# A decoder layer's last attention group: output products in earlier slots, two tiles summed ahead of the others

## The diff under test

The products of tile 0 with heads 0 and 1 are made in slots 12 and 14 of the last group, into the bank PG. After the slots, tiles 0 and 1 get all four heads ahead of tiles 2 and 3; the transposes of tiles 0 and 1 stand ahead of the last head of tiles 2 and 3. VectorE makes the low half of batch 1's last head ahead of the norm of tiles 0 and 1, and adds the first two biases of expert 0 ahead of the routing.

```diff
+WO_LAST = (12, 14)
...
             o_low_half(0)
-            wo_add(KVH - 1, 0, fbank[0])
+            wo_add(KVH - 1, 0)
             wo_add(KVH - 1, 1, fbank[1])
             dve.wait_ge(S["wo_add"], 4 * KVH - 2)
             stats(2)
+            o_low_half(1)
             apply_norm(2)
-            o_low_half(1)
             xT_low(2)
...
+            dve.wait_ge(S["ld_be"], 16)
+            bias(0, 0, 0, first=True)
+            bias(0, 0, 1, first=True)
             dve.wait_ge(S["const_ready"], 4 + NE)
...
             for u in range(2):
                 for t in range(TT):
-                    bias(0, u, t, first=True)
+                    if u or t > 1:
+                        bias(0, u, t, first=True)
...
                     if t == 0 and h == 0:
                         pe.wait_ge(S["b_split"], g + 1)
+                        pe.wait_ge(S["o_lo"], 4 * g + (2 if len(heads) > 1 else 1))
+                    if t == 0 and h == 1:
                         pe.wait_ge(S["o_lo"], 4 * g + 2)
...
                     values(g, s, first)
+                if final and s in WO_LAST:
+                    if s == WO_LAST[0]:
+                        pe.wait_ge(S["wo_add"], 4 * g)
+                    wo_job(g, 0, heads=(WO_LAST.index(s),))
...
             pe.wait_ge(S["exp_done"], END - 1)
-            for t in (0, 1):
-                wo_job(KVH - 1, t, fbank[t], (0, 1))
+            wo_job(KVH - 1, 1, fbank[1], (0, 1))
             values(KVH, 2)
             values(KVH, 3)
+            for t in (0, 1):
+                wo_job(KVH - 1, t, (PG, fbank[1])[t], (2,))
+            for t in (0, 1):
+                wo_job(KVH - 1, t, (PG, fbank[1])[t], (3,))
+            values(KVH, 4)
+            values(KVH, 5)
             pe.wait_ge(S["exp_done"], END)
             for t in (2, 3):
-                wo_job(KVH - 1, t, fbank[t], (0, 1))
-            for h in (2, 3):
-                for t in (0, 1):
-                    wo_job(KVH - 1, t, fbank[t], (h,))
-            values(KVH, 4)
-            values(KVH, 5)
-            for t in (2, 3):
-                wo_job(KVH - 1, t, fbank[t], (2,))
+                wo_job(KVH - 1, t, fbank[t], (0, 1, 2))
+            xT_transpose(2)
             pe.wait_ge(S["o_lo"], 4 * KVH + 1)
             for t in (2, 3):
                 wo_job(KVH - 1, t, fbank[t], (3,))
-            xT_transpose(2)
```

More of the change, by code:

```diff
@@ L1044, in _, with bias @@
             xT_low(3)
+            def bias(ep, u, t, first=False):
+                J = 8 * ep + 4 * u + t
+                dve.wait_ge(S["f_mm"], J + 1)
+                if not (first and u == 0 and t < 2):
+                    dve.wait_ge(S["relu_done"], J - 1)
+                dve.tensor_tensor(zb[t % 2], fbank[t], be_s[:, 2 * ep + u, :], ALU.add).then_inc(S["z_done"], 1)
+            dve.wait_ge(S["ld_be"], 16)
+            bias(0, 0, 0, first=True)
+            bias(0, 0, 1, first=True)
             dve.wait_ge(S["const_ready"], 4 + NE)
@@ L1066, in _ @@
             dve.tensor_tensor(wsel[:, :, :], wsel[:, :, :], wtmp[:, :, :], ALU.add).then_inc(S["lg_w"], 1)
[L1067 to L1074, removed]
             def gather(J, t):
```

## The computation

```python
x = layernorm(x + mamba_scan(x))                 # (2, 256, 512)
x = layernorm(x + cross_attention(x, context))   # 32 query heads, 8 key/value heads of 128
x = layernorm(x + experts(x))                    # 8 experts, the 2 best by logits, mean of relu
...
out = softmax(q @ k.T * scale) @ v               # keys: context (512) and x itself (256)
return out.reshape(bsz, q_len, HEADS * HEAD_DIM) @ Wo
...
logits = x @ W_gate + b_gate
_, top_idx = top_k(logits, 2)
y_all = relu(einsum('bsd,edh->bseh', x, W_e) + b_e)
return take_along_axis(y_all, top_idx[..., None], axis=2).mean(axis=2)
```

## The kernel as it stood

| what | before |
|---|---|
| median of 3 runs | 810.66 us (810.35 to 811.58) |
| the profiled execution, its time / span in the trace | 813.08 us / 811.3 us |
| TensorE busy | 733.5 us, 90% |
| VectorE busy | 598.1 us, 74% |
| ScalarE / GpSimd busy | 473.6 us, 58% / 393.5 us, 48% |
| chain that ended last | TensorE 50%, VectorE 29% of the span |

### One profiled run, no edit

One profiled execution on the slowest core, in us unless ns is written; L12 is line 12 of the kernel. 1 busy time (PEld: TensorE's weight loads), 2 busy tenths in 40 slices (PEclk: granted clock), 3 DMA queues, 4 the chain that ended last, 5 costly groups with the idle time before them and its releaser, 6 DMA issues.

```text
span 811.3 us, 15392 instructions
## 1 busy us (share of the span) xinstructions
PE 733.5 (90%) x5448; PEld 451.9 (56%) x5448; DVE 598.1 (74%) x997; ACT 473.6 (58%) x1054; POOL 393.5 (48%) x347
## 2 busy tenths in 40 slices
PE   4469888889998899999999799999999998889995
PEld 2136444454455566765766575766766666554442
DVE  4988999994337876777876766876877868457665
ACT  4875687664546775675774665764855756223221
POOL 2799999945213524315324305323341354048881
PEclk8788999999999999999999999999999999999999
DMA  7802542115355797786886956886985987811311
GB/s 230 351 1 47 157 83 44 36 27 140 43 143 144 131 170 157 143 167 127 155 163 120 171 106 124 164 166 108 188 148 106 185 163 131 175 53 57 100 52 52
DMA packets 246459, 101.92 MB, mean 126 GB/s; under 512 B 230049, under 2 KB 230113, under 8 KB 245489
## 3 DMA queue, kind: packets, MB, share of 16 engines
q1 hardware_dynamic: 244432, 100.76, 58.8%
q10 hardware_dynamic: 1952, 0.19, 0.2%
HBM read 43.18 MB, written 1.11 MB: 55 GB/s over the span
## 4 chain that ended last, share of the span: by engine, by line
PE 50%; DVE 29%; issue 9%; ACT 6%; POOL 3%; DMA 1%; ACTq 1%; DVEq 0%; POOLq 0%
PE SR L1428 9%; PE POG L1279 9%; PE POG L1320 8%; DVE SR L870 7%; DVE mx L983 6%; PE POG L1256 5%; PE SR L1294 5%; PE SR L1130 4%; PE SR L1299 3%; PE POG L1130 3%; DVE RA L963 2%; DVE negb L994 2%; PE SR L1265 2%; ACT RB L722 1%; DVE RB L963 1%
## 5 line engine op out<-in xcount | busy, mean ns | idle before, releaser
L722 ACT ACTIVATE RB<-SR,negb,cq 128x768 f32<-128x768 f32 x128 | 126.7, 990 | 135.9 <-DVE negb L994 134.9
L480 POOL TENSOR_TENSOR cq<-ssq,half 128x4 f32<-128x4 f32 x32 | 33.2, 1038 | 236.7 <-DVE ssq L957 236.7
L418 POOL TENSOR_TENSOR RB<-RB 128x512 f16<-128x512 f32 x96 | 135.8, 1415 | 8.0
L983 DVE TENSOR_REDUCE mx<-SR 128x1 f32<-128x768 f32 x128 | 121.3, 948 | 5.7 <-PE SR L1299 5.7
L1294 PE MATMUL SR<-kTc,RA 128*128 (+1 forms) x384 | 105.2, 383 | 5.7 <-issue 4.5
L1320 PE MATMUL POG<-RA,RB 128*128 128x128 f16 x768 | 106.2, 220 | 0.0
L1320 PE MATMUL POG<-RA,Vc_hi 128*128 128x128 f16 x1024 | 93.3, 220 | 6.7 <-DVE RA L968 3.8
L416 POOL TENSOR_SCALAR RB<-RB 128x512 f16<-128x512 f32 x96 | 65.0, 677 | 55.5 <-PE POG L1279 41.4
L1320 PEld LDWEIGHTS POG<-RA,Vc_hi 128*128 (+1 forms) x1024 | 72.9, 98 | 25.0 <-issue 7.2
L1256 PE MATMUL POG<-RB 128*128 128x512 f16 x360 | 83.9, 383 | 2.6 <-POOL RB L418 2.6
L1428 PE MATMUL SR<-RB 128*128 128x512 f16 x384 | 83.5, 379 | 2.8 <-DVE RB L897 1.7
(11 more groups left out here) (145 smaller groups left out, 1295.6 us busy)
## 6 DMA issues: line engine op xcount, KB each, us to landing
RB<-wa SPq DMA_DIRECT2D x48, 256.0 KB, 4.4
RB<-wb SPq DMA_DIRECT2D x48, 256.0 KB, 4.3
RB<-scratch SPq DMA_DIRECT2D x16, 512.0 KB, 5.9
kTc<-pieces SPq DMA_DIRECT2D x4, 1024.0 KB, 9.0
RA<-be SPq DMA_DIRECT2D x1, 2048.0 KB, 7.9
RB<-xT SPq DMA_DIRECT2D x4, 256.0 KB, 3.8
Vc_hi<-pieces SPq DMA_DIRECT2D x1, 1024.0 KB, 18.0
RB<-pieces SPq DMA_DIRECT2D x1, 1024.0 KB, 19.9
```

Of the source, the lines that this page charges most:

```text
L418: last = pool.tensor_tensor(w[1][:, c, :], f[:, c, :], w[0][:, c, :], ALU.subtract)
L722: act.activation(Pb[s % RING], ring(ph + s)[0], ACT.Exp, scale=cq[:, h, t:t + 1], bias=negb[:, s:s + 1], accum_out=lsum[:, s:s + 1]).then_ ...
L983: dve.reduce_max(mx[:, s:s + 1], ring(ph + s)[0], AX.X).then_inc(S["mx_done"], 1)
```

## Forecast, written ahead of the run

The prediction took TensorE, alternating between work and waits and then almost always busy in the experts, as the bound. Transposes 3.0 us earlier and the bias wait of 1.09 us sum to 4.1 us: 806.6 us, range 805.4 to 808.4.

## Timing with the edit

New time over old: 0.9959, so close to no change.

The changed kernel took 807.89 us (median of six runs, 807.14 to 809.83), the kernel before 812.02 us over six runs beside it (810.35 to 812.95). The ratio is 0.9959, 95% interval 0.9945 to 0.9972: about 3.3 us less, with 2.3 to 4.5 us inside the interval; the two medians lie 4.1 us apart. The forecast was 4.1 us less, to 806.6 us. The profiled execution of the changed kernel took 808.71 us, with a span of 806.9 us (before: 813.08 and 811.3 us).

The account below looks back on a forecast made before the run.

Parts of the forecast that it names:

- Transposes 3.0 us earlier: After the slots: transposes of tiles 0 and 1 start near 707.0 instead of 710.00 us, first expert near 709.8 instead of 712.78.
- the wait of 1.52 us ahead of the last six products: TensorE's wait for the last low half, to go because VectorE makes that half ahead of the norm.
- the 1.47 us of these six: Last six output-projection products, put behind the transposes to fill the time of the copies; 1.47 us.
- where it had said 2.1: Sums, statistics and norm of tiles 0 and 1 start about 2.1 us sooner, under TensorE's work.
- had that tile land just ahead of its use: End of the slots: the last tile of transposed probabilities lands just ahead of its use, most of VectorE's slip absorbed.
- two biases ahead of the routing end the wait of 1.09 us: Experts: TensorE's wait for the first bias, which stands behind the routing, ends; 1.09 us.
- whatever brings the second expert forward reaches the end: Experts: TensorE is busy 70.36 of 70.40 us from 729.60 us, so an earlier second expert should shorten the whole.
- the six products of tile 0 bring nothing in the tail: After the slots: moving them out leaves a gap where TensorE waits for probabilities anyway, so no gain there.
- slot 12 wait about 1 us for the weight split: Last group: tile 0's products in slot 12 wait about 1 us for GpSimd's split, estimated done near 682.
- VectorE slip by 0.2 to 0.4 us: Last group's slots: VectorE's chain may come 0.2 to 0.4 us later.
- the full queue of transposes absorbs this: The queue behind VectorE is already full, its last two issues taking 4.56 us from 694.23, so most slip is absorbed.
- The way to a slower kernel that the prediction feared most: Slot 12's wait pushes scores, probabilities and the queue's last transposes by 6 us: 812.6 us; chance of slower 0.04.

## Review

### Why the prediction was right in direction and too large

**The main cause.** The kernel became faster because TensorE's work after the last slot was reordered: tiles 0 and 1 complete 12 products earlier, and the transposes stand ahead of the last six products. With that order put back (and with it the last low half behind the norm, whose place alone brought nothing), and all else of the change kept, the kernel took 812.43 us, the kernel before beside it 812.34 us, a ratio of 1.000 (0.998 to 1.002), where the whole change had 0.9959. In the traces the way from the value product that waits for the third-last transposed tile of probabilities to the transposes of tiles 0 and 1 fell from 12.50 to 9.98 us, 2.5 us. The two early biases gave 0.8 us more, and that value product came 0.46 us later: 2.9 us together.

**Transposes 3.0 us earlier.** The prediction summed the wait of 1.52 us ahead of the last six products and the 1.47 us of these six. The sums of tiles 0 and 1 came 2.6 us sooner behind that value product (3.16 us after it in place of 5.75), where it had said 2.1. The 3.0 us held where the last tile of probabilities had landed in time: with tile 0's products in slots 13 and 15 the same way took 9.52 us, 3.0 us less than before. In the changed kernel's own trace it was 2.5 us less, since the last value product waited for its tile: it started 0.46 us after the one ahead of it was done (each takes 1.02 us, and 1.48 us lie between the starts). The prediction had that tile land just ahead of its use, with nothing to spare; here it landed just behind, and that step failed by 0.46 us. The size of this wait differs from trace to trace: it was 0.4 us with tile 0's six products back behind the slots, and nothing with them in slots 13 and 15.

**The wait of 1.52 us was put down to the wrong part.** The prediction said that it goes because the low half comes ahead of the norm. With the low half alone back behind the norm no wait came back. It was the order of the products: the norm is now made under 18 products of tiles 2 and 3, so that either order of the two on VectorE is early enough.

**The step that failed in every trace: two biases ahead of the routing end the wait of 1.09 us, and whatever brings the second expert forward reaches the end.** This term, 1.1 us of the sum, was too large: it measured 0.8 us. Experts are counted from 0 here. The wait went, and expert 1 began 1.2 us earlier against expert 0; but expert 2 then waited for GpSimd's split of its weights, which starts only when expert 0 is done. From the transposes to the end it was 101.30 us before, 100.47 us after; all six traces with the early biases have this wait of 0.28 to 0.29 us, and with the two biases alone put back behind the routing it was gone. That TensorE was busy 70.36 of 70.40 us there said nothing of how near the next engine was behind it. In the trace of before GpSimd's last piece for expert 2 ended at 738.80 us (a start at 737.64 and 1.16 us), 1.2 us ahead of TensorE's need at 740.0 (expert 1 starts at 729.64, and its 48 products take 10.4 us): that was all the room. With expert 1 brought forward by 1.2 us and the four pieces taking 9.9 us from the first start to the last end in place of 9.7, the need came first. The last of them before:

```profile
737.64 1.16 POOL L418 TENSOR_TENSOR RB<-RB 128x512 f16<-128x512 f32 x1
```

The timeline of GpSimd in the changed kernel, the pieces for expert 1 and then those for expert 2:

```profile
717.51 1.16 POOL L419 TENSOR_TENSOR RB<-RB 128x512 f16<-128x512 f32 x1
...
725.57 0.62 POOL L417 TENSOR_SCALAR RB<-RB 128x512 f16<-128x512 f32 x1 [5.08 <-PE SR L1436]
726.27 1.55 POOL L419 TENSOR_TENSOR RB<-RB 128x512 f16<-128x512 f32 x1
...
731.69 1.66 POOL L419 TENSOR_TENSOR RB<-RB 128x512 f16<-128x512 f32 x1
733.32 0.61 POOL L417 TENSOR_SCALAR RB<-RB 128x512 f16<-128x512 f32 x1
734.01 1.47 POOL L419 TENSOR_TENSOR RB<-RB 128x512 f16<-128x512 f32 x1
```

The last piece ends at 735.48 us, TensorE goes on at 735.62. The subtraction of the first line took 1.16 us, beside VectorE's adds of biases, which have one input in PSUM. The four for expert 2 took 1.47 to 1.66 us, beside VectorE's adds of the experts' results to x (0.67 to 1.08 us each). The Trainium skill, GPSIMD Engine Reference, section Specifications, says that GpSimd's SBUF interfaces are shared with VectorE and that there is contention with VectorE instructions that have two SBUF inputs. The adds to x have two, and the durations agree with it, though no run here took the adds away.

**The slots.** The prediction had the six products of tile 0 bring nothing in the tail: right, with them back behind the slots the trace was 0.2 us shorter from the value product of slot 10, the point from which all traces are counted, to the end (132.12 against 132.36 us), within what single traces differ by. It had slot 12 wait about 1 us for the weight split; it waited 1.58 us, until GpSimd's last piece ended at 681.15 us. It had VectorE slip by 0.2 to 0.4 us; its last maximum came 13.83 us after slot 10's product in place of 12.72, a slip of 1.1 us. That the full queue of transposes absorbs this is borne out for the third-last tile: with the six products in slots 13 and 15 the last maximum stood at 12.72 us again, yet the transposes that the value product waits for were issued 16.90 us after slot 10's product, against 16.85 us in the changed kernel and 16.65 us before. That value product started at 21.29 to 21.97 us in the five traces with the slip and at 21.45, 21.74 and 21.94 us in the three without, so the 0.46 us by which it was later in the changed kernel (21.91 against 21.45) is within what the landing of one and the same transpose differs by. The way to a slower kernel that the prediction feared most, these transposes 6 us later, did not come.

**The sum and the level.** The forecast was 4.1 us; the pair of traces shows 2.9 us, the ratio 3.3 us (2.3 to 4.5), so that the timed runs alone would not exclude 4.1. Of the difference to 2.9 us, 0.46 us is the last tile, about 0.3 us GpSimd, the rest the later landing of the third-last tile. Without the two landings, which differ from trace to trace, 3.0 and 0.8 us are left, 3.8 us. The figure of 806.6 us missed above all by where it started: 810.66 us, a median of three runs of the kernel before, where more runs of it had medians of 812.0 and 812.3 us, from 810.3 to 815.9. Those 1.4 us and more are larger than any error in the sum. By the ratio the changed kernel stands at 808.7 us, just above the range of 805.4 to 808.4 us; that its median of 807.89 us of six runs lies inside the range and 4.1 us below the 812.02 us beside it does not prove the sum, as the traces account for 2.9 to 3.8 us.

### What to carry to other kernels

When two chains of tiles share one engine at the end of a stage, finish the first pair wholly, start its transposes, and keep a few products of the second pair for the time in which other engines copy: here 12 products let by and six kept back were worth up to 3 us of 12.5. Before a wait is counted as a gain, look for the engine that is released by the same event and must deliver next; a full busy share of the leading engine hides how close it is. A place that is changed on an engine off the path should be tried alone: two of the five moves here, the slots and the low half, brought nothing.

### What the runs showed of the hardware

The same instructions reached slot 10 of the last group at 673.89 to 676.58 us in eight traces. The changed kernel's trace is 0.15 us behind that of before ahead of the turn of the loop over the groups, and 1.50 us ahead of it behind that turn, which is the part of the difference between the spans that is not the change's. There TensorE is idle for 4.1 to 4.5 us with nothing to wait for that the profile shows, and then runs at half the clock (1.2 in place of 2.4 GHz). Two stretches behind that turn in the kernel before, given as length, busy time of TensorE, its weight loads, VectorE, ScalarE and GpSimd, granted clock, DMA:

```profile
463.60:466.40 2.80, 2.75 (x15) 1.83 (x16) 0.62 (x1) 0.00 (x0) 0.00 (x0) 0.50 1.15 220
466.40:468.80 2.40, 2.40 (x16) 1.58 (x15) 1.55 (x4) 1.67 (x3) 0.00 (x0) 0.50 0.03 3
```

and of the changed kernel, which had the full clock back for the second slot:

```profile
463.60:466.40 2.80, 2.80 (x17) 1.87 (x18) 0.74 (x1) 0.00 (x0) 0.04 (x1) 0.52 1.62 206
466.40:468.80 2.40, 2.40 (x34) 1.90 (x32) 2.22 (x5) 1.80 (x3) 0.00 (x0) 1.00 0.08 15
```

The Trainium skill, TensorE: Matmul & The Clock Gate, section What's actually happening, says that the number of products at the low clock varies from run to run of one kernel; these traces agree: in the two stretches 31 products ran at half the clock before, and about 17 in the changed kernel, whose work is the same up to there.

The clock also fell after the slots, in four of eight traces, for 1.65 to 1.69 us each: twice behind the waits for the transposed probabilities (granted 0.67 in the mean from 698.00 to 703.20 us with the low half put back), of 1.4 and 1.1 to 1.2 us; twice in expert 0, behind transposes and routing products, with TensorE busy 2.66 of 2.70 us before it in the one and all of 2.70 us in the other. Both falls behind those waits came in traces in which tile 0's six products had left the waits, two of six such; neither of the two traces with the products there had one. Whether the emptied waits bring it about is open, and whether it happened in timed runs cannot be seen.
